# A cross-attention and feed-forward kernel: the front and its loop in another order, and attention joined with the output stage in one block

## The chip, the cores and the metric

The program runs on all 8 cores of one Trainium2 chip. Each core computes 256 of the 2,048 rows of the output by itself, with no exchange between cores. The metric is the device time in microseconds of the slowest core, as a median of several runs.

## The reference, cut to what matters

Two layers are applied to `x` (4 x 512 x 512). Layer 0 normalises the rows, multiplies them block by block with fp8-rounded values of the context, adds the result, and runs a feed-forward network with a router over 8 experts that differ by a low-rank adapter. Layer 1 is cross-attention with 16 heads against the context, with values, keys, queries and probabilities rounded to integer steps, then an output projection and a feed-forward network of ternary weights:

```
q, k, v = z @ Wq + bq, ctx @ Wk + bk, ctx @ Wv + bv   # each rounded to steps of its own scale
p = round(softmax(q k^T / sqrt(32)) * 255)            # per head, 32 wide
x = x + (p v) @ Wp + bp
u = bitlinear(norm(x), w1)                            # 8-bit activations, ternary weights
x = x + bitlinear(relu(u)^2, w2)
```

## The kernel before, in words

Three functions follow each other, each with one block (`nc.Block()`) that holds a program for each engine, written out by hand; engines meet at semaphores only, and at the end of a block all five wait for each other. Within an engine the order is the order of the text. SP issues nearly all transfers in the order of its text, so a wait in it holds everything behind it. TQ = 256 rows of a core are QT = 2 tiles of 128; KB = 4 blocks of 128 make up D = 512; F = 2048 is FB = 16 blocks of 128.

**The front** (`build_front`, one block, 0 to 243 us). First the statistics of `x` and of the context's blocks (L562 to L657) and, on TensorE beside them, value products: 16 pieces (g, n) of `V = Wv^T ctx`, each 4 parts (`v_part`, L805) of one fp32 matmul of 512 columns, which the trace shows as 2 records each. EARLY = 7 pieces lie ahead of the loop, five more in it (`loop_piece(f)` = 7 + f, f = 0 to 4), the last four after it and in the attention block. Two PSUM halves `KP` are used in turn (`KP_USES`), so each product waits until the product two uses before is read. Ahead of the loop TensorE also transposes the normalised rows (`z_transpose`, L867), computes the router's logits (L774 to L776 into `shared_banks`), the adapter product, and, after VectorE has made the masks of the two chosen experts (`MK`, L696), transposes these (L916) and spreads the ratio (L920). Products in three parts (`product`, L774 to L776) take operands split into a high and a low half: ScalarE makes the high half (`high`, L423), GpSimd subtracts for the low one (`minus`, L287).

The loop over f = 0 to 15 does, on TensorE: `adapter(f, 0)` (L851), `w1(f + 1)`, from time to time two transposes of value steps (`v_transpose`, L818, at the f of `V_TURN_AT`), a value product if one is due, `k_product(f + 1)`, `adapter(f, 1)`, `down(f - 1)` and `k_transpose(f)` (L832). All transposes share one PSUM bank `KTR`, handed on by `turn`: the next waits until ScalarE or VectorE has read the one before. ScalarE does in each f: gelu (L518), copy of the key steps (`k_copied`, L466), `v_copied`, `v_added` (L457), `high_ctx(f + 2)`, the second gelu (L530), `high_w1(f + 2)`, up to two sums of absolute weights (L449), the high half of the mix, `high_w2(f + 1)`. VectorE does `k_steps(f)` (L595 to L613), the mix (L722, L723), and at f = 0 and 4 the whole of `v_steps(g)` (L584 to L590: largest, scale, round, convert). `v_steps(0)` stands ahead of the router's softmax. At f = 7 (`MEANS_AT`) TensorE sums the weight totals into `KTR`; VectorE reads them only after that iteration's mix (L737 to L740), and `k_transpose(7)` waits for it. After the loop: the experts' end, the second normalisation, queries.

**Attention** (`build_attention`, one block, 243 to 351 us). A round w = 0 to 7 holds 4 heads for 128 rows, in 8 units u of 1,024 keys. Per unit: TensorE makes scores (L1279), VectorE scales them and takes the largest (L1194, `mx_s`), ScalarE takes the exponential per head (L1142, 2,048 wide), TensorE transposes (L1307, 8 of 128x128) into one of three banks, ScalarE (L1135) or VectorE (L1218) copies out, TensorE multiplies with the values (L1319, 8 of 32 columns), VectorE divides by the sum (`output`, L1211). In the last round ScalarE copies the units of `LAST_ON_ACT` = (0, 2), VectorE the other six. GpSimd makes the biases of the exponential, rounds the ternary weights, and in the last round multiplies `Wp` with the value scales (L1127).

**Output** (`build_output_and_bitlinear`, one block, 351 us to the end). TensorE transposes the attention output (L1589, 4 per tile, fp32), ScalarE copies (L1491), TensorE projects (L1597, 4 fp32 matmuls of 512 columns per tile, 2 records each), VectorE adds, normalises and rounds a tile (L1510 to L1526), GpSimd adds the bias `bp` to `x` (L1462) and takes powers; VectorE takes the absolute value of the gains (L1566). Then for each tile: transposes (L1605), copy (L1429), the hidden product (L1613), relu and squares on ScalarE, VectorE's rounding, transposes (L1638), the output product (L1646). `keep_busy` matmuls (L1626) fill TensorE's waits.

## Time and profile before

| what | us |
|---|---|
| median of 3 runs (lowest, highest) | 393.44 (393.38, 401.54) |
| the profiled execution: its own time | 393.61 |
| its span, slowest core (core 3; 0 also 391.8) | 391.8 |
| spans of the other cores | 373.0 to 391.0 |
| granted clock, mean of a core, cores 0 to 3 / 4 to 7 | 0.906 / 0.974 (medians) |

The page counts TensorE (PE) as busy for 338.9 us of the span, VectorE (DVE) 273.2, ScalarE (ACT) 209.4, GpSimd (POOL) 157.5. The span runs from the first to the last instruction of a core; the execution's own time is 1.8 us longer. The granted clock is a share of full speed, 2.4 GHz.

### The profile page before, as it was taken

The numbers are of one execution on the slowest core, as the hardware profiler recorded it, in microseconds if no ns is written. First come the engines' busy times: TensorE is split into PE (matmuls) and PEld (weight loads), VectorE is DVE, ScalarE is ACT, GpSimd is POOL, SyncE is SP. The second block draws the span as 40 slices with busy tenths as digits, with TensorE's granted clock in tenths as the row PEclk, the third lists the DMA queues.
The fourth block names the chain that finished last, engine by engine and source line by source line (L and its number), as shares of the span: only waits on it lengthen the run. The fifth ranks groups of instructions, "written<-read, shape, count | busy, mean of one in ns | idle before, by whom it ended". The sixth has DMA issues, their size and how long they took to land. (4 is left out here: it accounts for less than half of the span.)

```text
span 391.8 us, 6194 instructions; the slowest of 8 cores (373.0 to 391.8 us)
## 1 busy us (share of the span) xinstructions
PE 338.9 (87%) x2232; PEld 220.4 (56%) x2232; DVE 273.2 (70%) x534; ACT 209.4 (53%) x325; POOL 157.5 (40%) x229
## 2 busy tenths in 40 slices
PE   0598799899999989999999998886888888768796
PEld 0243367556766867788787643354655665554342
DVE  1698986096233584775677564999999999865873
ACT  1243424435645566333453512695989998960571
POOL 1100660222423525444554110275488684864310
PEclk9988778888888888888999999998999999987999
DMA  6999803024145363223331054968789899200001
GB/s 136 267 319 232 257 0 107 6 103 133 48 168 175 101 208 108 67 69 100 141 86 52 0 170 165 317 207 274 280 226 298 242 272 346 75 3 0 0 0 56
DMA packets 17327, 56.94 MB, mean 145 GB/s; under 512 B 2448, under 2 KB 3216, under 8 KB 14224
## 3 DMA queue, kind: packets, MB, share of 16 engines
q1 hardware_dynamic: 17008, 56.01, 46.0%
q10 hardware_dynamic: 288, 0.52, 0.5%
q8 instruction: 18, 0.29, 0.3%
q14 instruction: 13, 0.11, 0.1%
HBM read 55.88 MB, written 0.66 MB: 144 GB/s over the span
## 5 line engine op out<-in xcount | busy, mean ns | idle before, releaser
L1194 DVE CUSTOM_DVE_ANT_0 d_scores<-d_ps,key_scales_bcast 128x1024 f32<-128x1024 f32 x64 | 76.3, 1219 | 4.1 <-ACT d_steps L1142 1.6
L1142 ACT ACTIVATE d_steps<-d_scores,d_bias,query_scales 128x2048 uint16<-128x2048 f32 x32 | 67.4, 2106 | 8.8 <-POOL d_bias L1118 8.8
L287 POOL TENSOR_TENSOR f_ffn_low<-f_ffn,f_w_high 128x512 fp32r<-128x512 f32 x32 | 43.5, 1360 | 64.8 <-ACT f_w_high L423 64.8
L805 PE MATMUL f_kp<-ctxT,key_scales_bcast 128*128 128x512 f32 x112 | 61.7, 701 | 0.0
L1279 PE MATMUL d_ps<-key_stepsT,query_stepsT 128*128 128x512 bf16 x128 | 39.0, 389 | 12.3 <-DVE d_max L1194 11.0
L1307 PE MATMUL shared_banks<-identb,d_steps 128*128 128x128 bf16 x512 | 35.7, 220 | 7.7 <-DVE d_stepsT L1218 5.1
L722 DVE TENSOR_TENSOR f_mix<-f_gelu,f_ratio_bcast 128x256 f32<-128x256 f32 x16 | 6.8, 425 | 47.8 <-ACT f_gelu L530 47.8
L805 PEld LDWEIGHTS f_kp<-ctxT,key_scales_bcast 128*128 128x128 f32 x112 | 24.0, 223 | 26.2 <-issue 26.0
L287 POOL TENSOR_TENSOR f_ctx_split<-ctxT,f_ctx_split 128x512 fp32r<-128x512 f32 x16 | 21.9, 1367 | 39.2 <-ACT f_ctx_split L423 39.0
L1307 PEld LDWEIGHTS shared_banks<-identb,d_steps 128*128 128x128 bf16 x512 | 29.3, 98 | 10.1 <-DVE d_stepsT L1218 6.6
L774 PE MATMUL f_kp<-f_wk_low_high,f_ctx_split 128*128 128x512 f32 x64 | 29.4, 459 | 0.0
L1319 PEld LDWEIGHTS d_po<-value_steps,d_stepsT 128*128 128x128 f16 x512 | 20.7, 97 | 15.1 <-DVE d_stepsT L1218 3.8
L457 ACT ACTIVATE key_scales_bcast<-f_kp,bvT 128x512 f32<-128x512 f32 x12 | 8.3, 688 | 38.8 <-PE f_kp L805 38.8
L530 ACT ACTIVATE f_gelu<-f_ph,f_bias 128x256 f32<-128x256 f32 x16 | 7.6, 478 | 39.5 <-PE f_ph L851 39.5
L776 PE MATMUL f_kp<-f_wk_low_high,f_ctx_split 128*128 128x512 f32 x64 | 27.1, 423 | 0.0
L775 PE MATMUL f_kp<-f_wk_low_high,f_ctx_split 128*128 128x512 f32 x64 | 27.0, 422 | 0.0
L373 POOL TENSOR_TENSOR f_rstd<-f_ve,power 128x1 f32<-128x1 f32 x6 | 3.6, 593 | 50.5 <-DVE f_ve L566 50.5
L774 PE MATMUL f_ph<-f_zT_split,f_w_high 128*128 128x256 f32 x64 | 22.1, 345 | 1.8 <-POOL f_ffn_low L287 1.8
L1135 ACT COPY d_stepsT<-shared_banks 128x512 uint32<-128x512 uint32 x37 | 20.8, 583 | 4.5 <-PE shared_banks L1307 4.5
L423 ACT CAST f_w_high<-f_ffn 128x512 fp32r<-128x512 f32 x32 | 19.8, 618 | 4.9 <-PE shared_banks L776 4.9
L851 PE MATMUL f_ph<-f_t,f_ffn 128*128 128x256 f32 x64 | 22.3, 434 | 0.0
L1319 PE MATMUL d_po<-value_steps,d_stepsT 128*128 128x32 bf16 x512 | 22.1, 177 | 0.2 <-DVE d_stepsT L1218 0.2
(270 smaller groups left out, 753.8 us busy)
## 6 DMA issues: line engine op xcount, KB each, us to landing
key_scales_bcast<-s_skT SPq DMA_DIRECT2D x16, 1024.0 KB, 7.2
f_ffn<-in_ffn SPq DMA_DIRECT2D x16, 640.0 KB, 5.0
key_scales_bcast<-in_w1T SPq DMA_DIRECT2D x8, 512.0 KB, 5.7
key_scales_bcast<-in_w2T SPq DMA_DIRECT2D x8, 512.0 KB, 6.8
d_w<-in_w1T SPq DMA_DIRECT2D x4, 1024.0 KB, 10.4
d_w<-in_w2T SPq DMA_DIRECT2D x4, 1024.0 KB, 12.7
ctxT<-in_ctxT SPq DMA_DIRECT2D x3, 1024.0 KB, 15.0
ctxT<-in_ctxT SPq DMA_DIRECT2D x4, 256.0 KB, 9.2
```

The costliest lines, as they stand in the source:

```text
L287: return eng.tensor_tensor(out.bitcast(F32R), x, y, ALU.subtract)
L774: pe.matmul(out, r(left[0]), r(right[0]), start=start, stop=False)
L775: pe.matmul(out, r(left[1]), r(right[0]), start=False, stop=False)
L776: return pe.matmul(out, r(left[0]), r(right[1]), start=False, stop=stop)
L805: step = pe.matmul(kp(("v", i)), WV[:, g, q, :], CTX[:, NB * n:NB * (n + 1), q, :], start=(q == 0), stop=(q == KB - 1))
L851: pe.matmul(PH[:, f % 2, 0:TQ], B1B(f), TA[:, k, :], start=False, stop=True, skip_group_check=(k == 1)).then_inc(h_s, 1)
L1135: act.copy(PT[:, u, :].bitcast(U32), PP[:, u % SLOTS, :].bitcast(U32)).then_inc(eva_s, 1)
L1142: act.activation(PI[:, j, :], S[:, j, :], ACT.Exp, bias=nb[:, w, j:j + 1], scale=c["sq"][:, w % QT, HG * (w // QT) + j:HG * (w // QT) + j ...
L1194: dve.tensor_tensor_reduce(S[:, j, h * HALF:(h + 1) * HALF], PS[:, u % 2, :], SK[:, head % RING, h * HALF:(h + 1) * HALF], 1.0, -3.0e38, A ...
L1279: last = pe.matmul(PS[:, h, q * 512:(q + 1) * 512], Q[:, w % QT, w // QT, j, :], K[:, w // QT, at:at + 512], start=True, stop=True)
L1307: last = pe.transpose(PP[:, u % SLOTS, t * 64:(t + 1) * 64].bitcast(BF16), PI[:, j, at:at + P].bitcast(BF16), c["identb"][:, :])
L1319: last = pe.matmul(PO[:, w % 2, j, :], PT[:, u, t * P:(t + 1) * P].bitcast(F16), V[:, 8 * h + t, HD * at:HD * (at + 1)], start=(h == 0 and ...
```

## The change

Ahead of the loop: EARLY is 8. TensorE does pieces 3 to 5 before the first transposes of z, a part of piece 6 between the two, the rest of it and half of piece 7 before the logits, the other half after the adapter product, and `w1(1)` before the ratio's product. `v_steps(0)` moves behind the masks, to just before the loop. In the loop: `v_steps` is cut in two (`v_largest`, then `v_steps`), placed at f = 0, 1 and 3, 4; the last value transposes move from f = 6 to 5; `high_w1(f + 2)` moves ahead of the second gelu; the weight totals are read from `KTR` right after `k_steps(7)`. The bias `bp` is loaded and added to `x` by GpSimd at the end of the front.

Attention and output are one block. TensorE transposes three quarters of the attention output before the last round's first transposes and runs the projection's parts between the last round's transposes and products; `wp` stays unscaled, and the value scales are applied while the transposed attention output is copied (VectorE, and ScalarE for one block); VectorE's work on the first tile of x lies between the last round's copies; ScalarE takes one more of these copies (unit 6) and the absolute gains. The stages after the projection keep their order.

```diff
-    EARLY = 7
+    EARLY = 8
-    V_STEPS_AT = {0: 1, 4: 2}
-    V_TURN_AT = {1: 0, 3: 1, 6: 2}
+    V_LARGEST_AT = {0: 1, 3: 2}
+    V_STEPS_AT = {1: 1, 4: 2}
+    V_TURN_AT = {1: 0, 3: 1, 5: 2}
...
+                sp.wait_ge(down_s, FB - RF + 1)
+                sp.dma_start(BP, row(a["bp"], D)).then_inc(raw_in[FB % RF], 16)
                 sp.wait_ge(*of_act("key_scales_copied"))
...
+                raw_ready(pool, FB)
+                for j in range(QT):
+                    pool.wait_ge(z_s, 2 * QT + 1 + j)
+                    pool.tensor_tensor(X[:, j, :], X[:, j, :], BP, ALU.add).then_inc(c["xb_s"], 1)
...
                         v_copied(2 * V_TURN_AT[f] + 1)
+                    if f + 2 < FB:
+                        high_w1(f + 2)
                     act.wait_ge(h_s, f * 2 + 2)
...
-                    if f + 2 < FB:
-                        high_w1(f + 2)
...
-                v_steps(0)
-
-
                 dve.wait_ge(*of_pe("logits"))
...
+                v_largest(0)
+                v_steps(0)
                 dve.wait_ge(bk_in, 16)
                 for f in range(FB):
                     gelu = GE[:, f % 2, :, :]
                     k_steps(f)
+                    if f == MEANS_AT:
+                        dve.wait_ge(*of_pe("ffn_w_totals"))
+                        dve.tensor_reduce(wt[:, :], blocks(KTR[:, 0:2 * CHUNKS], CHUNKS), AX, ALU.add).then_inc(iw_s, 1)
...
-                v_product(3)
-                v_product(4)
-                for j in range(QT):
-                    pe.wait_ge(z_s, QT + j + 1)
-                    z_transpose(ACC[:, j, :], j, zp_s)
-                v_product(5)
+                for i in range(3, 6):
+                    v_product(i)
+                pe.wait_ge(z_s, QT + 1)
+                z_transpose(ACC[:, 0, :], 0, zp_s)
+                v_part(6, 0)
+                pe.wait_ge(z_s, QT + 2)
+                z_transpose(ACC[:, 1, :], 1, zp_s)
+                for q in range(1, KB):
+                    v_part(6, q)
+                for q in range(2):
+                    v_part(7, q)
...
-                v_product(6)
+                for q in range(2, KB):
+                    v_part(7, q)
                 pe.wait_ge(mk_s, 2 * QT)
...
+                w1(1)
                 pe.wait_ge(mk_s, 3 * QT)
...
-    LAST_ON_ACT = (0, 2)
+    LAST_ON_ACT = (0, 2, 6)
...
+                act.wait_ge(*c["g2_in"])
+                act.activation(c["g2"], c["g2"], ACT.Abs).then_inc(g2a_s, 1)
+                act.wait_ge(otp_s, 4)
+                act.wait_ge(svs_s, 1)
+                act.activation(oT[:, 1, KB - 1, :], PS[:, 0, 512 + 3 * P:1024], ACT.Identity, scale=c["sv_steps"][:, KB - 1:KB]).then_inc(ot_s, 1)
...
+                w = NW - 1
+                for t in range(QT):
+                    o_copied(t)
+                copy_out(w, 1)
+                output(w - 1)
...
+                copy_out(w, 3)
+                copy_out(w, 4)
+                copy_out(w, 5)
+                end["x_added"](dve, 0, PX[0])
+                end["x_spread"](dve, 0)
+                copy_out(w, 7)
+                inverse_sums(w)
+                end["x_centred"](dve, 0)
+                output(w)
+                end["x_scaled"](dve, 0)
+                end["x_stepped"](dve, 0)
+                end["x_added"](dve, 1, PX[1])
...
+                w = NW - 1
+                pe.wait_ge(mx_s, NW * U)
+                pe.wait_ge(o_s, NW - QT)
+                for t in range(QT):
+                    o_transpose(t, range(KB - 1))
+                transposes(w, 0)
+                transposes(w, 1)
+                products(w - 1, U - 2)
+                products(w - 1, U - 1)
...
+                project(0, 0)
+                transposes(w, 2)
+                transposes(w, 3)
...
+                o_transpose(0, (KB - 1,))
+                project(0, 1)
+                products(w, 0)
+                products(w, 1)
+                project(0, 2)
+                transposes(w, 4)
+                transposes(w, 5)
+                pe.wait_ge(ot_s, QT + 1)
+                project(0, 3)
+                transposes(w, 6)
+                transposes(w, 7)
+                for u in range(2, 6):
+                    products(w, u)
+                project(1, 0)
+                products(w, 6)
+                products(w, 7)
+                project(1, 1)
+                project(1, 2)
+                pe.wait_ge(o_s, NW)
+                o_transpose(1, (KB - 1,))
+                pe.wait_ge(ot_s, QT + 2)
+                project(1, 3)
+                end["tensor"](pe)
```

## Rows read from the trace of the kernel before

**Rows 1.** Windows by stage, core 3: length, busy PE to POOL, PE clock, DMA.
```profile
28.00:184.00 156.00, 147.01 (x616) 101.11 (x615) 95.26 (x193) 72.35 (x137) 57.76 (x46) 0.81 0.38 117
184.00:243.00 59.00, 58.33 (x256) 38.69 (x254) 37.38 (x72) 22.61 (x43) 18.06 (x15) 1.00 0.34 113
```
**Rows 2.** PE's waits, 30 to 80 us: sum, times, longest.
```profile
PE shared_banks L867 <- DVE wp_scaled L571: 2.5, 2, 1.4
PE f_ph L774 <- POOL f_ffn_low L287: 1.8, 1, 1.8
PE f_ktr L818 <- ACT key_stepsT L466: 0.4, 1, 0.4
```
**Rows 3.** PE's waits, 80 to 250 us.
```profile
PE f_ktr L832 <- DVE f_qk_steps L613: 1.2, 1, 1.2
PE f_ktr L832 <- DVE weight_inverse L740: 0.9, 1, 0.9
```
**Rows 4.** Timeline of the front before the loop: start, length, instruction.
```profile
45.73 5.69 PE L805 MATMUL f_kp<-ctxT,key_scales_bcast 128*128 128x512 f32 x8
...
54.86 0.18 DVE L679 TENSOR_TENSOR f_logits<-shared_banks,f_br 128x16 f32<-128x16 f32 x1 [0.85 <-PE shared_banks L905]
...
56.48 4.37 PE L805 MATMUL f_kp<-ctxT,key_scales_bcast 128*128 128x512 f32 x8
...
57.63 1.86 DVE L696 TENSOR_SCALAR f_mask<-expert,f_topf 128x128 bf16<-128x128 f32 x4
```
**Rows 5.** Windows: the front at 46 us, the end of attention, the output's start.
```profile
46.00:50.00 4.00, 4.00 (x6) 1.57 (x5) 4.00 (x5) 1.57 (x3) 4.00 (x4) 0.55 0.34 126
...
343.00:349.00 6.00, 3.85 (x86) 3.60 (x84) 3.07 (x6) 5.98 (x7) 4.16 (x8) 1.00 0.01 3
...
352.00:356.00 4.00, 3.32 (x8) 1.92 (x8) 2.47 (x1) 1.18 (x2) 3.59 (x2) 0.50 0.01 2
```
**Rows 6.** Timeline of VectorE's value steps in the loop, first and last instruction.
```profile
78.67 2.28 DVE L584 TENSOR_REDUCE f_av<-key_scales_bcast 128x1 f32<-128x2048 f32 x1
...
82.69 1.23 DVE L590 TENSOR_SCALAR f_vT_steps<-key_scales_bcast 128x2048 bf16<-128x2048 f32 x1
```
**Rows 7.** Timeline of ScalarE between f = 0 and 1, first and last of eight.
```profile
75.29 0.62 ACT L423 CAST f_w_high<-f_ffn 128x512 fp32r<-128x512 f32 x1
...
79.09 0.56 ACT L466 COPY key_stepsT<-f_ktr 128x512 bf16<-128x512 bf16 x1
```
**Rows 8.** Timeline of the last round of attention.
```profile
339.59 1.21 DVE L1194 CUSTOM_DVE_ANT_0 d_scores<-d_ps,key_scales_bcast 128x1024 f32<-128x1024 f32 x1
...
341.99 0.56 PE L1319 MATMUL d_po<-value_steps,d_stepsT 128*128 128x32 bf16 x16
...
342.84 1.10 PE L1307 MATMUL shared_banks<-identb,d_steps 128*128 128x128 bf16 x16 [0.30 <-ACT d_steps L1142]
...
345.70 2.12 ACT L1142 ACTIVATE d_steps<-d_scores,d_bias,query_scales 128x2048 uint16<-128x2048 f32 x1
```
**Rows 9.** Timeline of the output stage, up to its first hidden product.
```profile
351.07 1.09 PE L1589 MATMUL shared_banks<-ident,attention_out 128*128 128x128 f32 x4 [0.72 <-PEq L1043]
...
353.75 5.16 PE L1597 MATMUL shared_banks<-wp_scaled,e_oT 128*128 128x512 f32 x8
...
359.83 3.67 PE L1597 MATMUL shared_banks<-wp_scaled,e_oT 128*128 128x512 f32 x8 [0.93 <-DVE x L1510]
...
363.52 0.43 DVE L1526 TENSOR_SCALAR e_x_steps<-e_centred 128x512 bf16<-128x512 f32 x1
...
365.08 3.63 PE L1613 MATMUL e_ph<-ctxT,e_x_stepsT 128*128 128x512 bf16 x16 [0.68 <-ACT e_x_stepsT L1429]
```
**Rows 10.** Timeline: the front's end, and the bias on GpSimd in the output stage.
```profile
233.66 0.55 DVE L571 TENSOR_SCALAR wp_scaled<-x,f_mv,f_rstd 128x512 f32<-128x512 f32 x1 [0.67 <-POOL f_rstd L373]
...
236.90 0.60 PE L867 MATMUL f_ph<-ident,wp_scaled 128*128 128x128 f32 x4
...
351.06 4.53 POOL L1462 TENSOR_TENSOR x<-x,key_scales_bcast 128x512 f32<-128x512 f32 x2 [3.37 <-POOLq L1043]
```

More of the change, by code:

```diff
@@ L501, in _ @@
                 v_added(5)
+                v_added(6)
                 act.wait_ge(*of_pe("logitsT"))
@@ L585, in v_steps @@
                     st.then(dve.tensor_scalar(sv, av[:, g:g + 1], 1.0 / QMAX, 1e-8, ALU.mult, ALU.max))
-                    st.then(dve.reciprocal(rv[:, g:g + 1], sv))
+                    st.did(dve.reciprocal(rv[:, g:g + 1], sv))
+                def v_steps(g):
+                    vt = VT[:, g % 2, :]
+                    st.settle()
                     st.then(dve.tensor_scalar(vt, vt, rv[:, g:g + 1], ROUND, ALU.mult, ALU.add))
@@ L734, in _ @@
                         v_steps(V_STEPS_AT[f])
+                    if f in V_LARGEST_AT:
+                        v_largest(V_LARGEST_AT[f])
                     if f == MEANS_AT:
[L736 to L737 removed]
+                        dve.wait_ge(iw_s, 1)
                         st.then(dve.tensor_scalar(c["mw"][:, 0:2], wt[:, :], 1.0 / (D * F), 1e-5, ALU.mult, ALU.max))
@@ L1041, in on_dve @@
             return tuple(u for u in range(U) if u not in on_act(w))
+    with ExitStack() as ctx:
+        end = output_programs(nc, c, a, out, Memory(nc, ctx), xb_s, g2a_s)
+        oT, PX = c["oT"], (PS[:, 1, 0:512], PS[:, 1, 512:1024])
+        otp_s, ot_s, px_s = (end[n] for n in ("o_transposed", "o_copied", "projected"))
         with nc.Block() as block:
@@ L1262, in between @@
                                 copy_out(w, v)
-                    if w + 1 < NW:
-                        scale_tile(w + 1, between)
-                    else:
-                        for u in range(U + 1):
-                            between(u)
-                        output(w)
+                    scale_tile(w + 1, between)
+                w = NW - 1
[3 more added lines that the diff above has]
+                output(w - 1)
+                dve.wait_ge(otp_s, 3)
+                dve.tensor_scalar(oT[:, 0, KB - 1, :], PS[:, 0, 3 * P:512], c["sv_steps"][:, KB - 1:KB], None, ALU.mult).then_inc(ot_s, 1)
+                copy_out(w, 3)
[10 more added lines that the diff above has]
+                end["x_added"](dve, 1, PX[1])
+                end["x_spread"](dve, 1)
+                end["x_centred"](dve, 1)
+                end["x_scaled"](dve, 1)
+                end["x_stepped"](dve, 1)
+                end["vector"](dve)
             @block.tensor
@@ L1351, in _, with o_transpose, project @@
                     scores(1, u)
-                for w in range(NW):
+                def o_transpose(t, blocks_of):
+                    for kk in blocks_of:
+                        last = pe.transpose(PS[:, 0, t * 512 + kk * P:t * 512 + (kk + 1) * P], O[:, t, kk * P:(kk + 1) * P], c["ident"][:, :])
+                    last.then_inc(otp_s, 1)
+                def project(t, kk):
+                    step = pe.matmul(PX[t], oT[:, t, kk, :], c["wp"][:, kk, :], start=(kk == 0), stop=(kk == KB - 1))
+                    if kk == KB - 1:
+                        step.then_inc(px_s, 1)
+                for w in range(NW - 1):
                     for j in range(HG):
```

561 lines of the change are left out of this document (279 added, 282 removed).

## The prediction

> **What bounds the kernel now.** I read the windows by stage first. From 28 to 184 us TensorE is busy for 147.0 of 156 us at a granted clock of 0.81, from 184 to 243 for 58.3 of 59 us at 1.00 [rows 1]: the front is TensorE's, and time comes out of it only where TensorE stands still or runs at a low clock. TensorE's waits name such places: 2.5 us for the normalised rows, 1.8 us for the low half of w1(2), 0.4 us for a copy out of `KTR` [rows 2], in the loop 1.2 us for the key steps behind `v_steps(2)` and 0.9 us for the weight totals [rows 3]. The windows add that after the first of them the clock fell to 0.55 for some 4 us [rows 5]. Attention (243 to 351 us) is VectorE's and ScalarE's until the last maximum is taken, at 339.59 + 1.21 = 340.8 [rows 8]. From there on everything ends the kernel one after another: the last round's exponentials, transposes and products, the end of the block, and the projection, which starts when attention is wholly done. The first hidden product starts at 365.08 [rows 9], 24.3 us after the last maximum. In 343 to 349 TensorE is busy for 3.85 of 6 us, and in 352 to 356 its clock is 0.50, the 1.2 GHz level, after that thin stretch [rows 5].
>
> **The end: attention joined with the output.** What follows 340.8 is, in the new order, nearly one chain on TensorE. Prices: an fp32 transpose at full clock 0.60 / 4 = 0.15 us [rows 10]; 16 transposes of a head's steps 1.10; products of a unit 0.56 / 2 = 0.28 [rows 8]; a part of the projection at full clock 3.67 / 4 = 0.92 [rows 9].
> - 8 transposes of the attention output: 1.2
> - 4 heads of steps: 4.4
> - 10 units of products (2 of round 6, 8 of round 7): 2.8
> - 8 parts of the projection: 7.3
> - the last hand-over (a block transposed, copied by ScalarE, taken up again), which nothing hides: I estimate 0.4, from the 0.59 us copies of four blocks' width and 0.02 to 0.04 us per semaphore.
>
> Sum 16.1, so the projection would end at 356.9. Does another engine hold it up? ScalarE's exponentials end at 345.70 + 2.12 + 0.2 = 348.0 now [rows 8]. They come about 0.5 us later, since the first transposes start behind six of the output's (0.9 us) and a copy lies between two exponentials; their transposes stand at 350 us in the new chain, so there is 1.5 us to spare. VectorE takes its copies (0.69 each) and the first tile of x between them. Its chain for a tile is 5.0 us long now (from 358.9, where the first projection ends, to 363.95) [rows 9]; in the new order the first tile's projection is done at 350.0, one copy (0.7), a reciprocal and one `output` (0.5) are fitted in, so its steps are ready at 350.0 + 5.0 + 1.2 = 356.2, before TensorE is free at 356.9. The transposes, copy and gaps up to the hidden product take 365.08 - 363.95 = 1.1 us as now [rows 9], so it starts at 358.0 instead of 365.1: **7.1 us less**. The second tile: 356.9 + 5.0 = 361.9 against 368.84, 6.9 us less. The stages after it keep their order, so the end moves by this. I take 7.0. The 24.3 us hold today two things that go: the low clock (the first projection took 5.16 instead of 3.67 us, four fp32 transposes 1.09 instead of 0.60 [rows 9, 10]), and the wait of the projection for all of attention. ScalarE's absolute value (some 1.9 us for 2,048 columns, and 1.3 for the table load ahead of it) lies between its last copy at 351 and the hand-over at 355.6, with 1.4 us spare; VectorE's 3.4 us for it were already hidden under the projection, so that is worth nothing.
> Bounds of this term: if the clock falls to 0.50 for the last half of the chain (6.6 us of TensorE work behind 349), this costs 6 us and leaves a gain of 1; upward I see no more than 8, when the copies and the hand-over overlap better.
>
> **The front ahead of the loop.** The moved work itself (product 7, 4.37 us at clock 0.81 [rows 4]; `w1(1)`, 1.6 us for its twelve matmuls of 256 columns, half of the columns of a key product of 3.25 us) costs the same before the loop as in it. What changes is the stops. The 2.5 us are filled with value products [rows 2], and with no stop ahead of it the product that took 5.69 us should take 4.37 as the next one did [rows 4], 1.3 less (1.0 of it ahead of the logits). Against this the logits come later: they now stand behind product 6 and half of 7. From the logits to the end of the masks VectorE takes 57.63 + 1.86 - 54.86 = 4.6 us [rows 4], which the adapter product (1.7) and all of product 6 (4.37) covered; now there are 1.7 and half of product 7 (2.2), so TensorE waits about 0.8 us. `w1(1)` covers the ratio. Net 2.5 + 1.0 - 0.8 = 2.7; I take 2.3, since I expect some of the low clock to return at another place.
> `v_steps(0)` (5.25 us as the one in the loop, from 78.67 to 83.92 [rows 6]) now ends about 5.3 us after the ratio. Behind it wait `k_steps(0)`, for which the second key product waits, and on ScalarE `v_added(8)` with all of its queue. It ends at about 71.6, and TensorE ends product 8 at 73.3: covered, with 1.7 us to spare.
>
> **The loop.** At f = 0 there is no `down`, so TensorE has little between `adapter(0, 1)` and what ScalarE must release. The 1.8 us wait for w1(2) goes, since its high half is made earlier. But what is late next is the copy out of `KTR`: from the high half at 75.29 to its end at 79.65 [rows 7] ScalarE does two gelus, two sums of weights and two high halves, and only the high half of 0.6 us leaves this chain. TensorE has `k_transpose(0)`, `adapter(1, 0)` and `w1(2)`, 2.4 us, beside a chain that stays near 4.9. So the wait moves from `w1` (1.8) and `v_transpose` (0.4) to `v_transpose` alone, about 2.2: gain 0.6, not 1.8. The 1.2 us behind `v_steps(2)` go, for the cut leaves 2.7 us on VectorE in f = 3 and 2.5 in f = 4, and the 0.9 us for the totals go, as they are read ahead of the mix [rows 3]. Against this the last value transposes at f = 5 come a whole iteration nearer to their steps: up to 1 us, I take 0.3.
> Sum of the front: 2.3 + 0.6 + 1.2 + 0.9 - 0.3 = 4.7 us, at the clock of 0.81. The clock rose at 184 us with the work unchanged [rows 1]. If it rises at the same time, 4.7 us of head start at 0.81 are 3.8 at full clock by the end of the front; if it rises with the work, 4.7. I take **4.0**. Bounds: 0 (every stop comes back elsewhere) to 6 (no low clock and no new wait).
> The bias on GpSimd: 2.3 us per tile in the output stage [rows 10], where it was hidden; in the front it ends near 238 us, before the block's end at 243, and its load stands in SP's queue ahead of the key scales, issued at f = 13 and landed long before.
> The Trainium skill (SBUF, section on the two separate sides) says that GpSimd and VectorE share a port pair, locked for a whole instruction. By it the first bias addition, which starts as the power ends, would hold the normalisation at 233.66 for up to 2.3 us. That ends at 236.5, before TensorE takes the result at 236.90 [rows 10]: by the rule and without it the sum is the same, but only 0.4 us are left.
>
> **Sum.** 393.6 (the profiled execution) - 7.0 - 4.0 = 382.6. The median is 0.2 below the profiled execution, so **382.5 us**, its own range 379.5 to 385.5.
>
> **The rivals.**
> *The front gives nothing.* TensorE's stops move to `v_transpose(0)`, the masks and f = 5. For it: that shift is what I find at f = 1; against it: the waits in rows 3 have a plain cause that goes. 393.5 - 7.0 = 386.5, no difference that counts (a measurement of this kernel tells about 2% from no change, 7.9 us). Chance 0.17.
> *The low clock stays in the end.* TensorE's chain is dense only from 341 on. If the clock still falls near 350, only 1 of the 7 us remains: 393.5 - 1 - 4 = 388.5. For it: it fell there before [rows 5]; against: it fell after a stretch with 3.85 of 6 us busy, which the new order fills. Chance 0.09.
> *The clock of 0.81 lasts longer* (the slower side). Place: the front from 184 to 243 us. The denser front could put off the rise. If it stays at 0.81 to the front's end, the 58.3 us of TensorE work [rows 1] take 71.8: +13.5, so 393.5 - 7.0 - 4.7 + 13.5 = 395.3, slower than before. It decides from a delay of about 50 us on, since each microsecond at 0.81 loses 0.23. For it: the level does change in mid-work; against: TensorE is as busy before 184 as after. Chance 0.07.
> *More than the sum.* No low clock anywhere, no wait for the masks, rise of the clock with the work: 393.5 - 8 - 6 = 379.5, or some less. Chance 0.12.
> My forecast has 0.55.
>
> **Numbers.** Faster by over 2% (below 385.6): 0.55 + 0.12 and a little of the others, 0.69; slower by over 2% needs the long 0.81 phase and a lost end together, 0.04; within 2%, 0.27. The range takes in the low-clock rival and, below, both upper bounds (379.5) and 3 us more, which a rise of the clock 13 us earlier would give (13 x 0.23): 376.5 to 389.5.
>
> **What would show it.** Right: the last maximum near 336.5 to 337, the first hidden product 17 us behind it instead of 24.3, TensorE at clock 1.00 in between; no wait for `f_qk_steps` or `weight_inverse` in the loop; one wait of about 2 us for `v_transpose` near 80 us and one below 1 us for the masks. Wrong: a clock of 0.50 behind the last maximum, TensorE waiting for VectorE's copies in the last round, a wait of `v_added(8)` for `v_steps(0)`, or a rise of the clock later than 184 us.

## The result, and the profile after

The changed kernel takes **383.36 us** (median of 10 runs), the kernel before, run in turn with it on the same chip, 393.85 us (10 runs): a ratio of 0.9743, with a 95% interval from 0.9707 to 0.9779. The forecast was 382.5 us. Ratios and intervals, here and below, leave out executions in which one half of the chip was slowed; medians are over all. The profiled execution of after took 382.76 us, its span is 381.0 us (core 7), against 391.8 us before: 10.8 us less. All eight cores lie between 377.0 and 381.0 us at a mean granted clock of about 0.91, as the slower die of before (cores 0 to 3, 0.906) did.

Where the 10.8 us went is read from three marks that both traces have: the first scores (VectorE's first `d_scores`), the last maximum, and the first hidden product. First the marks, VectorE and TensorE in the timeline of the kernel before (the other two stand in [rows 8, 9]):
```profile
244.09 1.22 DVE L1194 CUSTOM_DVE_ANT_0 d_scores<-d_ps,key_scales_bcast 128x1024 f32<-128x1024 f32 x1 [0.57 <-PE d_ps L1279]
```
and in the timeline of the changed kernel, core 7 (start, length, instruction, and in brackets the idle time ahead with what ended it):
```profile
242.01 1.22 DVE L1231 CUSTOM_DVE_ANT_0 d_scores<-d_ps,key_scales_bcast 128x1024 f32<-128x1024 f32 x1 [0.57 <-PE d_ps L1341]
...
337.21 1.22 DVE L1231 CUSTOM_DVE_ANT_0 d_scores<-d_ps,key_scales_bcast 128x1024 f32<-128x1024 f32 x1
...
339.20 1.06 PE L1369 MATMUL shared_banks<-identb,d_steps 128*128 128x128 bf16 x16
340.10 0.56 PE L1381 MATMUL d_po<-value_steps,d_stepsT 128*128 128x32 bf16 x16
340.50 1.10 PE L1420 MATMUL d_ps<-wp_scaled,key_scales_bcast 128*128 128x512 f32 x2
341.44 1.06 PE L1369 MATMUL shared_banks<-identb,d_steps 128*128 128x128 bf16 x16
...
351.31 0.27 PE L1416 MATMUL d_ps<-ident,attention_out 128*128 128x128 f32 x1
352.04 1.12 PE L1420 MATMUL d_ps<-wp_scaled,key_scales_bcast 128*128 128x512 f32 x2 [0.46 <-ACT key_scales_bcast L1215]
353.00 0.39 PE L1699 MATMUL shared_banks<-identb,key_scales_bcast 128*128 128x128 bf16 x4
354.07 3.63 PE L1709 MATMUL e_ph<-ctxT,key_scales_bcast 128*128 128x512 bf16 x16 [0.68 <-ACT key_scales_bcast L1535]
```
- Up to the first scores: 244.09 to 242.01, **2.1 us less** (forecast 4.0).
- First scores to the last maximum's end: 96.7 before, 96.4 now.
- From there (338.4) to the first hidden product (354.07): **15.6 us**, where it was 24.3, 8.6 less (forecast 7.1, an interval of 17.2). The projection's first parts stand between the transposes of the last round, and TensorE goes from one to the next with hardly a gap.
- From the hidden product to the end of the span: 26.7 before, 26.9 now.

The hidden product started at 354.07, which is 11.0 us earlier than in [rows 9], and this sum is the forecast's; but of its two terms one was forecast 1.5 too small and the other 1.9 too large. One core set against one core is a coarse measure: TensorE's first instruction stands at 13.82 us on core 3 of before and at 11.97 on core 7 of after, and 1.2 us of this are left when TensorE takes up value product 3 (33.28 and 32.13 us), ahead of the first place where the two kernels differ: more than half of the 2.1 us is not the change's. Averages are better. At product 3 the four cores 0 to 3 of before and the eight of after are 0.3 us apart; the first scores stand at 243.3 and 240.8, 2.5 us less; and from the start of the last maximum to the first hidden product it is 25.1 us before (the four cores lie between 23.2 and 26.0) and 16.8 to 17.1 on every core of after, 8.2 less.

The windows by stage (length, busy time of PE, PEld, DVE, ACT and POOL, clock, DMA share, GB/s), to be read against [rows 1, 5]:
```profile
28.00:184.00 156.00, 148.59 (x616) 103.64 (x617) 100.15 (x190) 73.62 (x138) 58.08 (x46) 0.80 0.37 117
184.00:243.00 59.00, 58.00 (x253) 37.74 (x251) 38.79 (x73) 22.35 (x43) 19.05 (x16) 1.00 0.33 107
...
80.00:85.00 5.00, 5.00 (x9) 2.02 (x7) 3.15 (x9) 0.70 (x1) 0.00 (x0) 0.60 0.41 142
338.00:344.00 6.00, 5.87 (x91) 4.61 (x88) 3.94 (x10) 6.00 (x8) 3.59 (x8) 1.00 0.02 4
344.00:350.00 6.00, 6.00 (x87) 4.08 (x86) 4.49 (x10) 4.10 (x5) 0.57 (x1) 1.00 0.01 3
350.00:354.00 4.00, 2.93 (x11) 1.13 (x9) 2.93 (x9) 1.87 (x3) 1.24 (x5) 1.00 0.00 0
```
Behind the last maximum TensorE is busy for 11.87 of 12 us, at clock 1.00 throughout; the 0.50 of before [rows 5] is gone. In the front it is busy for 1.6 us more than before, but the clock is 0.80 instead of 0.81. The row of 80 to 85 us shows one place of a low clock, 0.60 there (0.50, the 1.2 GHz level, from 80 to 82). A second one lies behind the stop at f = 5, named below: from 134 to 136 us the clock is 0.59 and from 136 to 138 it is 0.50, and the key product there takes 4.6 us up to TensorE's next group, where it takes 3.25 at 0.81. Before had one such stretch, the one of 46 to 50 us. TensorE's waits name what lies ahead of it, and one more (28 to 80 us, then 80 to 240):
```profile
PE f_ktr L834 <- ACT key_stepsT L474: 1.9, 1, 1.9
PE f_ph L906 <- ACT query_stepsT L489: 1.1, 1, 1.1
PE f_ph L906 <- DVE x L669: 0.8, 1, 0.8
PE shared_banks L938 <- DVE f_mask L706: 0.8, 1, 0.8
...
PE f_ktr L834 <- DVE f_vT_steps L602: 3.0, 1, 3.0
PE f_ph L848 <- DVE f_qk_steps L779: 0.2, 1, 0.2
```
The five waits of [rows 2, 3], in sum 6.8 us, are gone or moved, as the forecast had it: 0.8 for the masks (forecast 0.8) and 1.9 for the value transposes of f = 1 (2.2). New is 3.0 for the value steps at f = 5, which I had put at 0.3; over the eight cores it lies between 1.7 and 4.0.

How these 3.0 us come about, in the timeline of ScalarE, VectorE and GpSimd around f = 4 and 5:
```profile
125.14 0.62 ACT L431 CAST f_w_high<-f_ffn 128x512 fp32r<-128x512 f32 x1 [2.83 <-DMA f_ffn<-in_ffn]
126.91 1.06 ACT L457 ACTIVATE key_scales_bcast<-key_scales_bcast 128x1024 f32<-128x1024 f32 x1 [0.77 <-DMA key_scales_bcast<-in_w2T]
...
129.24 0.39 ACT L431 CAST f_mix_split<-f_mix 128x256 fp32r<-128x256 f32 x1
129.67 0.42 DVE L289 TENSOR_TENSOR f_mix_split<-f_mix,f_mix_split 128x256 fp32r<-128x256 f32 x1 [1.58 <-ACT f_mix_split L431]
130.01 1.28 DVE L599 TENSOR_SCALAR key_scales_bcast<-key_scales_bcast,f_rv 128x2048 f32<-128x2048 f32 x1
130.24 2.17 POOL L289 TENSOR_TENSOR f_ffn_low<-f_ffn,f_w_high 128x512 fp32r<-128x512 f32 x1 [3.10 <-ACT f_w_high L431]
131.32 2.17 DVE L602 TENSOR_SCALAR f_vT_steps<-key_scales_bcast 128x2048 bf16<-128x2048 f32 x1
```
VectorE writes `v_steps(2)` at the very end of f = 4, behind the mix, which waits for ScalarE's cast, which waits for two weight sums held up by a DMA. TensorE wants the steps at the start of f = 5, and the iteration before has no value product in it any more, so nothing covers the wait. (`f_w_high` at 125.14 is the high half of w1, the one at 129.54, not shown, that of w2; GpSimd's subtraction at 130.24 belongs to w2.)

### The profile page after: what moved, and what is told of

It reads as the page before. It is cut to its first block and busy times, and to the rows that moved or that the text cites. A ratio compares the mean times of both kernels' runs of the same rounds, so it can differ in the third digit from the quotient of the medians.

```text
span 381.0 us, 6192 instructions; the slowest of 8 cores (377.0 to 381.0 us)
## 1 busy us (share of the span) xinstructions
PE 336.6 (88%) x2232; PEld 220.7 (58%) x2232; DVE 276.6 (73%) x535; ACT 212.1 (56%) x326; POOL 151.3 (40%) x226
## 5 line engine op out<-in xcount | busy, mean ns | idle before, releaser
L289 POOL TENSOR_TENSOR f_ffn_low<-f_ffn,f_w_high 128x512 fp32r<-128x512 f32 x32 | 42.2, 1318 | 69.2 <-ACT f_w_high L431 69.2
L737 DVE TENSOR_TENSOR f_mix<-f_gelu,f_ratio_bcast 128x256 f32<-128x256 f32 x16 | 11.0, 690 | 39.7 <-ACT f_gelu L541 39.7
L821 PEld LDWEIGHTS f_kp<-ctxT,key_scales_bcast 128*128 128x128 f32 x112 | 24.4, 226 | 26.7 <-issue 26.4
L289 POOL TENSOR_TENSOR f_ctx_split<-ctxT,f_ctx_split 128x512 fp32r<-128x512 f32 x16 | 22.6, 1409 | 35.0 <-ACT f_ctx_split L431 34.8
L790 PE MATMUL f_kp<-f_wk_low_high,f_ctx_split 128*128 128x512 f32 x64 | 29.5, 460 | 0.0
L792 PE MATMUL f_kp<-f_wk_low_high,f_ctx_split 128*128 128x512 f32 x64 | 27.6, 432 | 0.0
L791 PE MATMUL f_kp<-f_wk_low_high,f_ctx_split 128*128 128x512 f32 x64 | 27.6, 431 | 0.0
L1341 PEld LDWEIGHTS d_ps<-key_stepsT,query_stepsT 128*128 128x128 bf16 x128 | 8.3, 97 | 22.2 <-DVE d_max L1231 19.0
```

Of the source, the lines that this page charges most:

```text
L289: return eng.tensor_tensor(out.bitcast(F32R), x, y, ALU.subtract)
L790: pe.matmul(out, r(left[0]), r(right[0]), start=start, stop=False)
L791: pe.matmul(out, r(left[1]), r(right[0]), start=False, stop=False)
L792: return pe.matmul(out, r(left[0]), r(right[1]), start=False, stop=stop)
L821: step = pe.matmul(kp(("v", i)), WV[:, g, q, :], CTX[:, NB * n:NB * (n + 1), q, :], start=(q == 0), stop=(q == KB - 1))
L1341: last = pe.matmul(PS[:, h, q * 512:(q + 1) * 512], Q[:, w % QT, w // QT, j, :], K[:, w // QT, at:at + 512], start=True, stop=True)
```

## The experiments

The chips differ. In the first group below (the end alone, the front alone, each of the two edits at f = 5 and f = 1) the kernel before took 395.51 us (median of 11 runs), in the second 384.39 (11), in the third 385.59 (11). In the first group cores 4 to 7 had the lower granted clock in every execution, of the kernel before too (0.916 against 0.966 on cores 0 to 3). There medians are set side by side without an interval, and beside them the mean span of cores 0 to 3 and of cores 4 to 7, for the kernel before 380.9 and 391.0 us.

**The end alone.** The changed kernel with the front of before (its bias add stays in the front):
```diff
-    EARLY = 8
+    EARLY = 7
-    V_STEPS_AT = {1: 1, 4: 2}
-    V_TURN_AT = {1: 0, 3: 1, 5: 2}
+    V_STEPS_AT = {0: 1, 4: 2}
+    V_TURN_AT = {1: 0, 3: 1, 6: 2}
...
```


> The joined attention and output block with the front in the order of the kernel before (the bias already loaded and added in the front). Theory (the joined end gives 8.6 us, as the two traces show from the last maximum to the first hidden product: 24.3 to 15.6): 393.8 - 8.6 = about 385.2 us, ratio 0.978. Rival (a part of the 8.6 us hangs on something that the front handed over): over 387.5.

Measured: 388.42 us against 395.51, 7.1 less (mean spans 373.0 and 383.7: 7.9 less on cores 0 to 3, 7.3 on cores 4 to 7). That lies past the rival's line as an absolute number, but the kernel before was slower here too; as a difference it lies between the two. So it was run again on another chip, beside its complement:

> The joined end with the front's order of before, repeated, since in the first run the low clock of 0.81 lasted on one die to the end of the front. Theory (the end gives 6.5 us of interleaving and 0 to 3 us more where the clock fell to half behind the thin stretch): 6.5 to 9 us below the kernel before. Rival (7 us is all, the rest of the changed kernel's gain is the front's): under 7.2.

Measured: 376.31 us, ratio 0.9771 [0.9714, 0.9829], 8.8 us less (by the interval 6.6 to 11.0). This fits what the traces said; and from the start of the last maximum to the first hidden product it is 16.8 to 17.1 us on all sixteen cores of the two traces of this kernel, so the end itself is the same in both groups.

**The front alone.** The kernel before with the front and loop of after, its bias add left in the output stage:
```diff
-    V_STEPS_AT = {0: 1, 4: 2}
-    V_TURN_AT = {1: 0, 3: 1, 6: 2}
+    V_LARGEST_AT = {0: 1, 3: 2}
+    V_STEPS_AT = {1: 1, 4: 2}
+    V_TURN_AT = {1: 0, 3: 1, 5: 2}
...
```


> The front and loop in the new order with the blocks of attention and output as before (the bias loaded and added in the output block). Theory (the front gives 2.1 us, the shift of attention's first instruction from 243.3 to 241.3): 391.7 us, ratio 0.995. My forecast had 4.0 here: 389.8. Rival (it gives nothing, the 2.1 us are a difference between cores and runs): 393.8.

Measured: 391.18 us against 395.51, 4.3 less, twice what the theory had (mean spans 374.4 and 385.4: 6.5 less on cores 0 to 3, 5.6 on cores 4 to 7); the rival with a front that gives nothing falls. On the other chip:

> The front's new order alone, repeated beside the others. Theory (the two parts are independent, so this and the run before add up to the changed kernel's gain): 3 to 6 us below the kernel before, and both gains together within 1.5 us of the changed kernel's. Rival (the two parts share a gain or disturb each other): the sum is off by more than that.

Measured: 378.8 us, ratio 0.9822 [0.9768, 0.9877], 6.9 us less, just above the expected 3 to 6. With the end alone that makes 15.7 us; the changed kernel on the same chip:

> The changed kernel again, as the measure for the three runs beside it. Expected: between its two ratios so far, 0.961 and 0.974; near 0.974 if the cores here spend much of the front at the clock of 0.81, near 0.961 if they don't.

Measured: 368.95 us, ratio 0.9572 [0.9517, 0.9627], 16.5 us less, at the lower edge of what I expected. The two halves add up. But together they are worth more here than in the first comparison, where the whole ratio was 0.9743 and not 0.957. What differs is the clock, and not only the chip. In some executions of the first comparison pairs of cores of the changed kernel ran at a mean clock of 0.98 to 0.995: their spans are 363.0 us on average (22 spans, 357.3 to 368.0), as on the other chip (363.1), against 378.7 on cores 4 to 7 of before (clock 0.968 to 0.985), 15.7 us less. At the lower clock the same chip shows 379.4 against 390.4, 11.0 less. (Before has one execution with its cores' spans here.) How this comes about shows in the front. The windows of core 3 of the end alone (front of before), and below them of core 5 of the changed kernel, on the same chip:
```profile
28.00:60.00 32.00, 24.36 (x99) 12.94 (x96) 28.30 (x72) 12.36 (x24) 13.85 (x14) 0.95 0.50 151
60.00:120.00 60.00, 55.59 (x256) 37.57 (x257) 31.00 (x56) 30.52 (x58) 17.86 (x13) 0.97 0.36 112
```
```profile
28.00:60.00 32.00, 28.33 (x123) 15.44 (x122) 23.12 (x71) 14.56 (x27) 13.95 (x14) 1.00 0.48 151
60.00:120.00 60.00, 55.43 (x271) 38.66 (x270) 42.70 (x62) 32.50 (x61) 20.39 (x15) 1.00 0.39 120
```
Here no core is at 0.81, and TensorE stands still for longer in the old front (busy for 24.4 of 32 us up to 60 us; the new one 28.3), since VectorE's and ScalarE's chains are as long as ever while TensorE's cover is shorter. The waits say the same: the one for the normalised rows takes 2.5 us at clock 0.81 [rows 2], and on core 5 of the kernel before, which ran at a mean clock of 0.985:
```profile
PE shared_banks L867 <- DVE wp_scaled L571: 4.2, 2, 3.0
PE f_ktr L832 <- DVE weight_inverse L740: 2.3, 1, 2.3
PE f_ktr L832 <- DVE f_qk_steps L613: 2.1, 1, 2.1
```
The first scores come at 225.1 us on average over the eight cores in the changed kernel of this chip and at 233.5 in the end alone: 8.4 us of front, where the die at 0.81 showed 2.5. These sizes are rough: in the trace of the front alone, with the same order, they come at 227.8, which makes 5.7, and in the first group the front gave 5.6 us at the lower clock as well.

**The last value transposes one iteration later.** Meant to take away the wait of f = 5 as the nearness of `v_steps(2)` explains it:
```diff
-    V_TURN_AT = {1: 0, 3: 1, 5: 2}
+    V_TURN_AT = {1: 0, 3: 1, 6: 2}
```


> The changed kernel with the last two value transposes back at f = 6 instead of 5. Theory (TensorE's wait of 3.0 us for the last value steps at f = 5 is all that the front lost against my forecast): that wait goes, nothing takes its place, and the attention block starts 2.0 to 3.0 us earlier: 380.4 to 381.4 us, ratio near 0.967. Rival (the same 3.0 us come back as a wait for another copy out of the shared bank at f = 6, or are taken by VectorE's key steps): 383.4, ratio 0.974.

**The product ahead of the transposes at f = 1.** Meant to fill the wait of 1.9 us and to keep the clock up behind it:
```diff
-                    if f in V_TURN_AT:
+                    if f in V_TURN_AT and f != 1:
                         v_transpose(2 * V_TURN_AT[f])
...
+                    if f == 1:
+                        v_transpose(2 * V_TURN_AT[f])
```


> The changed kernel with the first value transpose of f = 1 behind the value product instead of ahead of it. Theory (the stop of 1.9 us near 78 us waits for a copy out of the shared bank by ScalarE, and the low clock in the 5 us behind it, 0.60, comes of that stop): the stop is filled, the product takes 4.4 instead of 5.75 us, together 2.5 to 3.2 us at 0.81, so about 380.6 us, ratio 0.967. Rival (the low clock is not tied to the stop, or ScalarE's queue, now held by the later transpose, gives it back): 382 to 383.4.

Measured, in the first group: 380.62 and 379.53 us against 395.51. The changed kernel did not run in that group; by the two halves' 7.1 and 4.3 us it would stand at 384.1, which makes some 3.5 and 4.6 us for these edits. By cores 0 to 3 (mean spans 362.1 and 363.2, where the halves would make 366.5) it is 4.4 and 3.3. Which edit gives more is not shown. The waits of TensorE from 28 to 240 us, first with the later transposes, then with the product first:
```profile
PE shared_banks L938 <- DVE f_mask L706: 1.4, 1, 1.4
PE f_ktr L834 <- ACT key_stepsT L474: 1.2, 1, 1.2
```
```profile
PE f_ktr L834 <- DVE f_vT_steps L602: 1.7, 1, 1.7
PE shared_banks L938 <- DVE f_mask L706: 1.4, 1, 1.4
```
Each edit takes away its own wait, `f_vT_steps` or `key_stepsT`, and leaves the other's. On cores 0 to 3, at the full clock, a part of the first comes back: with the later transposes TensorE waits for `f_qk_steps` for 2.6 to 4.2 us in sum before 170 us, in the changed kernel at the full clock for 0 to 1.9. What of the low clock behind the stop at f = 1? The product on core 4 in three kernels, first with the product ahead of the transposes:
```profile
76.03 3.60 PE L821 MATMUL f_kp<-ctxT,key_scales_bcast 128*128 128x512 f32 x8
```
then with only the later transposes, where it stands behind a stop of 1.3 us, and in the changed kernel of the second group, behind one of 1.9 us:
```profile
74.09 3.65 PE L821 MATMUL f_kp<-ctxT,key_scales_bcast 128*128 128x512 f32 x8
```
```profile
74.76 5.35 PE L821 MATMUL f_kp<-ctxT,key_scales_bcast 128*128 128x512 f32 x8
```
So not every stop costs the clock. In the first comparison the stop is 1.9 us on all eight cores of the changed kernel, and on all eight the clock falls to the half level behind it (there the product takes 5.75 us on core 7, against 4.37 at 0.81). In its traces of the second and third groups the stop is 1.8 to 1.9 us on six cores, of which four fall, and 1.2 to 1.3 on ten, of which none does. In the first group the two kernels give 3.60 and 3.65 us on core 4, so there the edit's gain on this core is the stop and not the clock.

To measure both edits together, the changed kernel and the one with both ran side by side:

> The changed kernel as it is, as the measure for its variants on this chip. Expected: the ratio of the first comparison, 0.974, within 0.971 to 0.978.

> The changed kernel with the last value transposes at f = 6 and the first of f = 1 behind the value product. Theory (the two stops are separate): both gains add up, 4 to 6 us below the changed kernel, and TensorE has no wait of over 1.5 us between 62 us and the end of the loop. Rival (each of them only uses up the same slack of VectorE and ScalarE, so the second gives nothing): no more than 1 us below the better one of the two alone, some 4 us below the changed kernel.

Measured: changed 370.91 us, ratio 0.961 [0.9552, 0.9669], outside the 0.971 to 0.978 that I expected, as this chip ran at the full clock; with both edits **363.65 us, ratio 0.9465 [0.9427, 0.9504]**, the fastest version of this study, 5.6 us below the changed one by the ratios. The windows of its core 4:
```profile
60.00:120.00 60.00, 57.54 (x279) 40.19 (x278) 43.87 (x64) 34.32 (x67) 22.82 (x17) 1.00 0.40 131
120.00:170.00 50.00, 47.24 (x259) 37.34 (x258) 36.78 (x66) 27.28 (x53) 25.85 (x20) 1.00 0.40 138
```
The clock no longer dips between 28 and 170 us on any core, though waits for `f_qk_steps` are left, 1.2 to 2.6 us the longest of each core. The first scores come 5.1 us earlier on average over the eight cores (219.9 against 225.0). The rival said 4 at most, and the two ratios alone don't tell 5.6 from 4; but cores 0 to 3 of the single edits have their first scores at 224.2 and 223.0, so the second edit does add. How much of this is the stops themselves and how much the clock behind them was not parted.

**The high half of w1 put back.** Is the 3.0 us wait due to the DMA that `high_w1` runs into (2.83 us of ScalarE idle), now that it stands ahead of the second gelu?
```diff
-                    if f + 2 < FB:
-                        high_w1(f + 2)
                     act.wait_ge(h_s, f * 2 + 2)
...
+                    if f + 2 < FB:
+                        high_w1(f + 2)
```


> The changed kernel with the high half of w1(f + 2) back behind the second gelu. Theory of the prediction (moving it gave 0.6 us at f = 1, where the wait only moved to the value transposes; elsewhere TensorE has nothing to wait for): 0.3 to 1.2 us slower than the changed kernel, with a wait of 1.5 to 2 us for the low half of w1(2) back in the trace and the wait for the copy out of the shared bank short again. Rival (it gave the whole 1.8 us): 1.8 us slower. Second rival (its new place holds ScalarE at f = 4 for a transfer that has not landed, and so makes the wait for the last value steps): faster, and that wait of 3 us is gone.

Measured: 369.74 us, ratio 0.9598 [0.9541, 0.9654], beside 0.9572 [0.9517, 0.9627] for the changed kernel: no difference that the intervals part (expected 0.3 to 1.2 us slower). The waits of its core 2:
```profile
PE f_ktr L834 <- DVE f_vT_steps L602: 3.2, 1, 3.2
PE f_ph L790 <- POOL f_ffn_low L289: 1.8, 1, 1.8
```
The wait for `w1(2)` is back (1.8 as in [rows 2]), as forecast; the wait at f = 5 stays at 3.2 us. So the place of `high_w1` is not its cause. That leaves the place of the transposes, which the later one showed directly. But the trace shows another cost of the new place, which lies off TensorE's path: the mix on VectorE, on the pages of before, of after and of this run:
```profile
L722 DVE TENSOR_TENSOR f_mix<-f_gelu,f_ratio_bcast 128x256 f32<-128x256 f32 x16 | 6.8, 425 | 47.8 <-ACT f_gelu L530 47.8
```
```profile
L737 DVE TENSOR_TENSOR f_mix<-f_gelu,f_ratio_bcast 128x256 f32<-128x256 f32 x16 | 11.0, 690 | 39.7 <-ACT f_gelu L541 39.7
```
```profile
L737 DVE TENSOR_TENSOR f_mix<-f_gelu,f_ratio_bcast 128x256 f32<-128x256 f32 x16 | 6.8, 424 | 26.6 <-ACT f_gelu L539 26.6
```
With `high_w1` ahead of the second gelu, GpSimd's subtraction for w1 runs beside the mix, which then takes 690 ns instead of 425; with it put back, 424.

**The projection last.** What of the end's gain is the interleaving, and what the clock? Everything stays in one block, but in the last round all transposes and products come first, and all eight parts of the projection behind them; VectorE's copies follow that order.
```diff
-                project(0, 0)
                 transposes(w, 2)
                 transposes(w, 3)
...
                 pe.wait_ge(ot_s, QT + 2)
-                project(1, 3)
+                for t in range(QT):
+                    for kk in range(KB):
+                        project(t, kk)
```


> The changed kernel, still one block, but with the transposes of the attention output and the whole projection behind the last round's products, as in the kernel before. Theory (the gain at the end is the interleaving: projection parts stand in TensorE's waits, and the clock does not fall to the half level behind a thin stretch): the clock falls to 0.5 near 350 us, the first hidden product starts 22 to 24 us behind the last maximum instead of 15.6, and the kernel is 6 to 8 us slower than the changed one. Rival (the gain is the missing end of the block and the copies that VectorE and ScalarE share): 1 to 3 us slower.

Measured: 377.86 us, ratio 0.9849 [0.9809, 0.9888]: 9.2 us above the changed kernel by the ratios. The expectation was 6 to 8. The projection and the hidden product on core 4, whose last maximum started at 320.69, then on core 5, where it started at 315.80:
```profile
333.96 10.09 PE L1420 MATMUL d_ps<-wp_scaled,key_scales_bcast 128*128 128x512 f32 x16 [0.55 <-ACT key_scales_bcast L1215]
347.15 3.19 PE L1700 MATMUL e_ph<-ctxT,key_scales_bcast 128*128 128x512 bf16 x7 [1.07 <-ACT key_scales_bcast L1526]
...
328.99 7.11 PE L1420 MATMUL d_ps<-wp_scaled,key_scales_bcast 128*128 128x512 f32 x16 [0.55 <-ACT key_scales_bcast L1215]
338.81 3.63 PE L1700 MATMUL e_ph<-ctxT,key_scales_bcast 128*128 128x512 bf16 x16 [0.68 <-ACT key_scales_bcast L1526]
```
On one core the interval from the start of the last maximum to the hidden product is 26.5 us, on the other 23.0, and on average over the eight 24.2. The windows of core 4 show why:
```profile
331.00:336.00 5.00, 3.41 (x11) 1.87 (x12) 1.57 (x4) 2.40 (x3) 0.00 (x0) 0.72 0.00 0
336.00:341.00 5.00, 5.00 (x9) 1.98 (x8) 0.34 (x1) 0.00 (x0) 0.00 (x0) 0.60 0.00 0
```
**The same with TensorE kept busy.** 15 matmuls (3, 5, 5 and 2; one of the four places is shown) whose result nobody reads fill gaps of the last round:
```diff
+                for _ in range(5):
+                    pe.matmul(PX[1], c["identb"][:, :], K[:, 0, 0:512], start=True, stop=True)
```


> As the run before, with 15 matmuls of 512 columns that nobody reads put into TensorE's waits of the last round (3, 5, 5 and 2). It computes nothing else. Theory (of the gain at the end some 3 us are clock: 1.5 on the first tile's projection, 1 on the transposes, the rest on what lies between, and the others are overlap): the clock stays at 1.00 and 2.5 to 3.5 us come back against the run before. Rival (the clock falls anyway, or the added matmuls delay the transposes by as much as they give): within 1 us of it.

Measured: 375.91 us, ratio 0.9797 [0.9745, 0.9849], about 2 us better than without them, but the two intervals overlap, so the time alone doesn't show a gain. The traces do: the projection takes 7.11 us on each of the cores 0, 4 and 5, and the interval is 23.3 to 23.5 us on all eight cores, 0.8 less than without them on average:
```profile
328.86 7.11 PE L1420 MATMUL d_ps<-wp_scaled,key_scales_bcast 128*128 128x512 f32 x16 [0.55 <-ACT key_scales_bcast L1215]
```
So of the end's gain the larger part is the interleaving: 23.3 - 16.85 = 6.5 us (16.85, from the start of the last maximum to the hidden product, is 354.07 - 337.21 in the fence above). The rest, 0 to 3 us, is the half clock, which a core meets or doesn't: in the kernel before, the interval was 25.5 on core 3 [rows 8, 9], but 22.6 on core 5, and 24.7 on average over the eight cores, so the end's gain is 7.8 us on average and some 1.4 of it the clock. Joining the two blocks gives nothing by itself that shows here: 23.0 us with the projection last in one block, 22.6 in two, each on a core 5 that kept the full clock.

## Why the prediction was right in sum, and where it missed

The time came out within 1 us of the forecast because two misses went against each other; that is luck, and the two terms show it.

- **The end: right in mechanism, 1.5 us too small.** TensorE's chain did set it, the clock stayed at 1.00, VectorE and ScalarE held nothing up, and the last hand-over cost 0.46 us of waiting (estimate 0.4). What I mis-sized is the price of the chain's pieces. I added listed durations, and these overlap at their ends: 16 transposes are listed at 1.06 us but the next group starts 0.90 later, 16 products at 0.56 with the next 0.40 later. With four heads at 1.10 and five pairs of products at 0.56 this makes 4 x 0.20 + 5 x 0.16 = 1.6 us, the distance from 17.2 to 15.6. Over all cores the end gave 7.8 to 8.2 us instead of this pair's 8.6, since the interval of before differs from core to core. The Trainium skill ("TensorE: Matmul & The Clock Gate", step-by-step section of part 2) says that the drain of one matmul overlaps the fill of the next; the rows agree.
- **The front ahead of the loop: the stops as forecast.** The wait for the normalised rows went, the masks cost 0.8 us as worked out, and `v_added(8)` waited for TensorE's product alone.
- **f = 1: the wait right, the clock behind it missed.** The wait moved from `w1(2)` to the value transposes, 1.9 us where I had 2.2, and putting `high_w1` back brought the old one again. What I left without a price of its own there is the product behind it: the clock fell to 0.60 from 80 to 85 us, and the product took 5.75 instead of 4.37 us. I had put 0.4 us aside (2.7 to 2.3) for a low clock that returns at another place; here alone it was some 1.3.
- **f = 3 and 7: right.** Neither `f_qk_steps` (L848 in after) nor `weight_inverse` is waited for in the loop of the profiled core. At full clock one of the two comes back elsewhere: on core 5 of the changed kernel in the third group TensorE waits 1.9 us for `f_qk_steps` of the keys, in two places.
- **f = 5: the step that failed.** "The last value transposes at f = 5 come a whole iteration nearer to their steps: up to 1 us, I take 0.3." It was 3.0 us, and the cause is the one that I named; only its cover was not counted. I should have laid VectorE's 3.45 us of `v_steps(2)` (0.9 of them held by GpSimd, as the last section shows) behind the mix of f = 4 against what TensorE still has there once the product is gone. Nor had I a term for the clock, which fell behind this stop too and made the key product some 1.3 us longer. The later transposes took this wait away (the product ahead of the transposes at f = 1 left 1.7 of it, the high half put back 3.2). With 0.3 replaced by 3.0 my sum for the front, 4.7, becomes 2.0, against 2.1 measured on the profiled cores. That this fits so well is chance: 1.2 of the 2.1 us come of an earlier start, the 2.0 leave out the low clock behind both stops, some 2.2 us more than I had put aside, and cores of one kernel differ by up to 4 us. By averages the front gave 2.5 us where I had 4.0; that f = 5 took the larger part of the difference is shown, the rest of the account stays open.
- **The bias: free, but by luck of another kind.** It ended at 234.42, yet the normalisation that started beside it took 1.48 us instead of 0.55. Its transpose came at 234.83, 1.8 us later. My price of 2.3 us for an addition came from [rows 10], where it runs beside 3.4 us of VectorE's absolute value; here each took 1.26 or 1.27.
- **The rivals.** The 0.81 did not last longer (184 us as before), the half clock did not come back into the end, and a front that gives nothing fell with the front alone. None of them explains the result; "more than the sum" is what the comparisons without a 0.81 phase show (ratio 0.957 to 0.961). The forecast named "no low clock anywhere" for it, but not that the waits which the change takes away are longer at the full clock.
- **What stays open.** The end alone gave 7.1 us in the first group and 8.8 in the third. Its own interval is the same in both (16.8 to 17.1), and that of before lies between 22.6 and 26.0 with the half clock, so I take both as the same gain; but a kernel before that always keeps the full clock there was not run. How the front's gain depends on the clock is shown in direction only.

## What to carry to other kernels

When a stage is split off a serial tail, price the new chain by the start-to-start spacing of its groups, not by the listed durations, and look whether the dense order also keeps the clock up. When a long piece of work is moved out of a loop, recount the cover of every hand-over of the iterations that it leaves, not just of the ones that it was meant to mend: here one wait of 3.0 us, more than the front gave in the first comparison, hung on a single number, and the low clock behind it came on top. Before two cores are set side by side, compare when each one starts. A change's worth depends on the clock that the cores are granted: here waits for VectorE and ScalarE were longer where TensorE was faster, and the whole change gave 15.7 us at the full clock and 11.0 at the lower one, on the same chip.

## What the runs showed of the hardware

- The same kernel before had a mean granted clock of about 0.91 on one die and 0.97 to 0.985 on the other in one execution, 391.8 against as little as 373.0 us of span; in the second and third groups, on another chip, it took 384.4 and 385.6 us. The changed kernel's gain went from 2.6% to 4.3% with it. The clock need not be one for a die: in one execution of the changed kernel cores 0 and 1 had 0.908 and 0.914, cores 2 and 3 0.991 and 0.994. And with both edits all eight cores had 1.00 from 28 to 170 us with TensorE busy for 57.5 of 60 us (core 4).
- A stop of 1.9 us at 77 us was followed by a clock of 0.50 for some 2 to 3 us on all eight cores of the changed kernel in the first comparison; on the other chip stops of 1.8 to 1.9 us at this place were followed by it on four of six cores, stops of 1.2 to 1.3 us on none of ten. With the product put into the stop no core fell there.
- VectorE and GpSimd held each other up in three places. One is the mix (425 and 690 ns, above). The normalisation at the front's end, [rows 10] 0.55 us, beside the bias, in the timeline of VectorE and GpSimd after:
```profile
231.52 1.26 POOL L426 TENSOR_TENSOR x<-x,f_ffn 128x512 f32<-128x512 f32 x1
231.59 1.48 DVE L580 TENSOR_SCALAR wp_scaled<-x,f_mv,f_rstd 128x512 f32<-128x512 f32 x1 [0.67 <-POOL f_rstd L377]
```
It lasts until 0.29 us behind the end of GpSimd's addition. The value steps and the low half of w2 at 130 us took 2.17 us each, where they take 1.23 [rows 6] and some 1.28 alone. The Trainium skill ("SBUF — State Buffer", section on the two separate sides) has the pair of ports locked for a whole instruction of one of them; these two places agree with it. My forecast weighed that rule at the right place and put its cost at up to 2.3 us; it was 0.9.
